# The exponential of the decay mask issued one half step earlier in a gated delta network

**Trace summary.** One profiled execution on the slowest core, in us unless ns is written; L12 is line 12 of the kernel. 1 busy time (PEld: TensorE's weight loads), 2 busy tenths in 40 slices (PEclk: granted clock), 3 DMA queues, 4 the chain that ended last, 5 costly groups with the idle time before them and its releaser, 6 DMA issues. The chain is left out here.

```text
span 2472.2 us, 52277 instructions
## 1 busy us (share of the span) xinstructions
PE 2070.6 (84%) x20574; PEld 1504.6 (61%) x20574; DVE 1276.1 (52%) x2898; ACT 1000.8 (40%) x2476; POOL 391.1 (16%) x452
## 2 busy tenths in 40 slices
PE   7889989498824588999999999999999998857884
PEld 4533355387722466677767766777677767637773
DVE  4434344312223466776677667767776776430222
ACT  1113321132211355556655665566556664412221
POOL 2011100200020022122212221222122212220002
PEclk9969989599966699999999999999999999958997
DMA  2100001910011110111011101110111010063102
GB/s 93 43 2 1 1 20 32 317 39 26 22 46 42 22 27 16 35 23 32 19 36 23 32 19 36 23 32 19 36 23 32 19 27 10 10 229 119 31 22 62
DMA packets 153321, 105.05 MB, mean 42 GB/s; under 512 B 89489, under 2 KB 139937, under 8 KB 153089
## 3 DMA queue, kind: packets, MB, share of 16 engines
q1 hardware_dynamic: 147184, 88.81, 12.7%
q0 software_dynamic: 4176, 11.41, 1.4%
q10 hardware_dynamic: 1728, 1.57, 0.2%
HBM read 83.14 MB, written 18.61 MB: 41 GB/s over the span
## 5 line engine op out<-in xcount | busy, mean ns | idle before, releaser
L1552 PE MATMUL dn_ps<-xnT,dn_w 128*128 128x512 f32 x512 | 257.8, 629 | 32.5 <-DMA dn_w<-in_W_qkvz_dram 21.0
L1905 DVE SCALAR_TENSOR_TENSOR dn_cv<-dn_raw,dn_cw,dn_cv 128x1024 f32<-128x1024 f32 x192 | 270.5, 1409 | 1.2
L594 PE MATMUL g_ps<-g_w,xnT 128*128 (+1 forms) x736 | 166.1, 379 | 0.0
L583 PE MATMUL g_ps<-g_xT,g_w_now 128*128 128x128 f32 x960 | 119.2, 285 | 51.1 <-DVE g_w_now L690 51.1
L1552 PEld LDWEIGHTS dn_ps<-xnT,dn_w 128*128 128x128 f32 x512 | 90.5, 196 | 112.8 <-issue 98.5
L1697 PE MATMUL dn_ps<-dn_wout,dn_oT 128*128 128x256 f32 x512 | 149.8, 417 | 6.2 <-ACT dn_oT L1712 3.7
L1712 ACT ACTIVATE dn_kdk<-dn_ps,dn_cf 128x128 f32<-128x128 f32 x256 | 80.2, 364 | 179.9 <-PE dn_ps L1592 179.8
L517 ACT ACTIVATE xnT<-g_ps,g_b_now 128x128 f32<-128x128 f32 x240 | 68.6, 368 | 208.5 <-PE g_ps L583 208.5
L583 PEld LDWEIGHTS g_ps<-g_xT,g_w_now 128*128 128x128 f32 x960 | 114.3, 199 | 62.2 <-issue 62.2
L594 PEld LDWEIGHTS g_ps<-g_w,xnT 128*128 128x128 f32 x736 | 136.4, 190 | 16.7
L1712 ACT ACTIVATE dn_raw<-dn_ps 128x512 f32<-128x512 f32 x128 | 76.5, 598 | 143.2 <-PE dn_ps L1552 143.2
(11 more groups left out here) (297 smaller groups left out, 4387.0 us busy)
## 6 DMA issues: line engine op xcount, KB each, us to landing
g_w<-in_fc_dram SPq DMA_DIRECT2D x32, 1024.0 KB, 14.2
dn_w<-in_W_qkvz_dram SPq DMA_DIRECT2D x16, 768.0 KB, 4.6
dn_x<-dn_cum_rows SPq DMA_DIRECT2D x32, 256.0 KB, 4.0
ys_rows<-g_ys SPq DMA_DIRECT2D x46, 128.0 KB, 1.7
g_xs<-xs_rows SPq DMA_DIRECT2D x34, 128.0 KB, 2.2
dn_wout<-in_W_out_dram SPq DMA_DIRECT2D x16, 256.0 KB, 2.8
xs_rows<-f_zeros POOLq DMA_DIRECT2D x23, 128.0 KB, 2.9
f_gate<-in_gateT_dram SPq DMA_DIRECT2D x16, 128.0 KB, 2.2
```

The source lines that it names most:

```text
L583: last = pe.matmul(h_b[2 * (i % 2) + half][:, q * P:(q + 1) * P], of(k, f), xT[i % 2][:, k, :], start=(k == 0), stop=(k == KD - 1))
L594: last = pe.matmul(y_b[i % 2][:, 0:D], hT[i % 2][:, f, :], of(f), start=(f == 0), stop=(f == NF - 1))
L1552: mm = pe.matmul(to, w[:, k, W_COL[u] * P:(W_COL[u] + 1) * P], m.xnT[:, k, b * T:(b + 1) * T], start=(k == 0), stop=(k == KD - 1))
L1905: ins = nc.vector.scalar_tensor_tensor(out=cv[:, u], in0=raw[:, u, :, tap:tap + T], scalar=cw[:, g, tap:tap + 1], in1=cv[:, u], op0=ALU.mu ...
```

**Timings so far.**

- median of 3 runs: 2479.31 us (2473.95 to 2485.05)
- profiled execution, its own time: 2473.95 us
- its span: 2472.2 us
- mean granted TensorE clock: 0.918
- PE busy: 2070.6 us (84%)
- DVE busy: 1276.1 us (52%)
- ACT busy: 1000.8 us (40%)
- POOL busy: 391.1 us (16%)
- Exp of the mask (L1780): 16 times, 1.06 us each, first at 792.8 us, last at 2023.1 us
- mask multiply on GpSimd (L1841): 16 times, 2.43 us each (median)

**Task.**

```python
g = jnp.cumsum(g.reshape(Bq, H, nc, chunk_size), axis=-1)
decay_mask = jnp.exp(jnp.clip(g[..., :, None] - g[..., None, :], -30.0, 30.0))
decay_mask = decay_mask * jnp.tril(jnp.ones((chunk_size, chunk_size), jnp.float32))
attn = -(jnp.einsum('bhcid,bhcjd->bhcij', k_beta, k) * decay_mask)   # strictly lower part
...
def chunk_step(state, c):
    ...
    intra = jnp.where(mask_upper1, 0.0, qk * dm_c)
    v_prime = v_c - jnp.einsum('bhld,bhde->bhle', kcd_c, state)
    inter = jnp.einsum('bhld,bhde->bhle', q_c, state) * ge_c[..., None]
    out = inter + jnp.einsum('bhij,bhjd->bhid', intra, v_prime)
    new_state = state * gel_c[..., None] + jnp.einsum('bhld,bhle->bhde', k_c * kd_c, v_prime)
    return (new_state, out)
```

**Modification.** The step "exps" is gone from the list of steps, and its work on ScalarE (table load and Exp) and on GpSimd (the multiply by the strict mask) is done in the step "caps". In `head_order`, "caps" stands in the slot before "update" and "turn" of the last chunks, and "exps" stood in the slot after them; in `whole_order` it stood two slots after "caps", and in `prepare_order` directly after it. No arithmetic, tile or wait is changed.

```diff
-    yield from ONE("rows", "caps", "exps")
+    yield from ONE("rows", "caps")
...
-        PO(3, 0) + TP2(1, 0), PO(3, 1) + TP2(1, 1) + ONE2("caps"), ONE2("exps") + TP2(1, 2) + several2("silu")("k0")]
+        PO(3, 0) + TP2(1, 0), PO(3, 1) + TP2(1, 1) + ONE2("caps"), TP2(1, 2) + several2("silu")("k0")]
...
-        PR(0, "A") + ONE("rows"), PR(1, "C"), PR(2, "C") + TP(0, 0, 1), PR(3, "A") + ONE("caps"), TP(0, 2, 3) + TP(1, 0), ONE("exps") + TP(1, 1, 2) + several("silu")("k0")])
+        PR(0, "A") + ONE("rows"), PR(1, "C"), PR(2, "C") + TP(0, 0, 1), PR(3, "A") + ONE("caps"), TP(0, 2, 3) + TP(1, 0), TP(1, 1, 2) + several("silu")("k0")])
...
         (ScalarE)
-                elif name == "exps":
+                elif name == "caps":
                     wait(act, "X_r", kh + 1)
                     wait(act, "C_e", kh * 4)
                     wait(act, "st_r", kh)
                     nc.scalar.activation(ex[:], x0[:], ACT.Exp).then_inc(s_["E_x"], 1)
...
         (GpSimd)
-                if name == "exps":
+                if name == "caps":
                     wait(pool, "E_x", kh + 1)
                     wait(pool, "C_e", kh * 4)
                     nc.gpsimd.tensor_tensor(nbs[:], over_head(strict), ex[:], ALU.mult).then_inc(s_["st_r"], 1)
```

**Outcome.** The edit cost 1.0% of the run time.

| | before | after |
|---|---|---|
| median | 2476.97 us (2473.95 to 2485.05, 4 runs) | 2503.73 us (2503.28 to 2504.63, 4 runs) |
| profiled execution, its span | 2472.2 us | 2499.9 us |
| mean granted TensorE clock | 0.918 | 0.911 |
| PE busy | 2070.6 us | 2083.6 us |
| DVE, ACT, POOL busy | 1276.1, 1000.8, 391.1 us | 1274.3, 999.6, 414.3 us |

The ratio is 1.0103 (95% interval 1.0078 to 1.0129): 26.8 us slower. TensorE, VectorE and SyncE issue the same instructions in the same order as before; ScalarE and GpSimd do the same instructions in another order.

A forecast was written before the change was run, and what follows sets the result against it. TensorE was taken to bound the kernel at each head's end; 2.65 - 1.06 - 0.25 = 1.3 us a head, times 15, gives 20 us, about 18 after the recurrence, on 2479: 2497 us, range 2480 to 2514 us.

The forecast's parts named there:

- The Exp can't start when it is issued: End of each head, ScalarE: table load done by 1362.75, then a wait for VectorE's clip until 1364.25; Exp ends near 1365.3.
- The projection waits about 3.3 us instead of 0.7: TensorE's projection behind the bank A copies starts about 2.65 us later, once a head, 15 times.
- Counting nothing for GpSimd: GpSimd's multiply moves ahead of the head's last gating, whose result is wanted several microseconds later; counted as no cost.
- Part is given back by a later wait for ScalarE: TensorE's 1.06 us wait 8 us later and 0.25 us of smaller waits absorb delay; 1.3 us a head stay.
- 20 us for the delay: The 1.3 us a head that stay on TensorE, times 15 heads.
- likeliest loss of 18 us: The 20 us less a few that the recurrence behind may take back, on 2479 us.

**Why the prediction was right: one delay a head on ScalarE's queue, and a step on the clock that was left out.**

The prediction was 2497 us in a range of 2480 to 2514 us, slower; the measured medians were 2503.73 against 2476.97 us. The main cause of the loss is ScalarE's order. With the Exp issued ahead of the copies that free PSUM bank A, TensorE's next projection waits 3.27 us a head instead of 0.71, which lengthens the head, and in most heads TensorE's granted clock falls to half in or behind that gap. At full clock the delay is 0.99 us a head; the falls cost 1.09 us a head more than they did before, on average.

**The Exp can't start when it is issued.** The prediction had the table load fill ScalarE's gap and ScalarE then stand 1.5 us for VectorE's clip. The trace after shows the stand: 1.52 us at its longest, 19.8 us in 13 waits. With VectorE's clip issued ahead of the residual add and the tap before it, and the Exp still early, the stand went, the projection's waits fell from 45.5 to 26.0 us in all, and the kernel took 2467.64 us, 0.29% below the kernel before (the clip's move without the early Exp was not run). So what made the change a loss is that the Exp was issued ahead of the copies before its input was ready, not that it was issued ahead of them.

**The projection waits about 3.3 us instead of 0.7.** Measured: 3.27 us in 13 of the 15 heads. The Exp's move on ScalarE alone gave 2500.94 us with the same 45.5 us of waits; the multiply's move on GpSimd alone gave 2474.43 us, 1.0007 times the kernel before (0.9992 to 1.0022). Counting nothing for GpSimd was right. With the changed order kept, but this projection put into the other bank, the kernel took 2479.53 us, 1.0027 times the kernel before: the release of the bank is the path by which most of the loss arrives.

**Part is given back by a later wait for ScalarE.** The prediction kept 1.3 us of 2.65 a head. In heads where the clock stayed at full speed, the stretch from the last transposes to the next gate projection went from 20.09 to 21.08 us, so 0.99 us stayed of 2.56: the later wait of 1.06 us and about half a microsecond of others were absorbed. This term came out smaller than forecast, 15 us in all and not 20.

**The sum had no term for the clock.** This is the step that missed. The same stretch averaged 20.43 us before and 22.51 us after, 2.08 us more and not 0.99. The rest, 1.09 us a head or about 16 us, is the clock: it fell in 12 of 15 heads, against 3 before, at about 1.6 us in most of them and 2.6 us in four. With 6 throwaway matmuls in the gap, which shorten no delay (21.0 us a stretch), the clock stayed at 1.00 in every one of these stretches, and the kernel took 2480.20 us, 1.0024 times the kernel before (1.0007 to 1.0041), against 1.0103 with the gap left idle. That took away 21 of the 27 us. It removed every fall in these stretches, and the kernel before has three of its own, which cost it 5 us in all; counted against the kernel before, about half of the loss went by the clock. The other executions agree: the share of the clock that was not granted, times the span, was 224 us on average in five executions of the changed kernel and 206 us in 38 of the kernel before, an estimated 17 us for the clock.

The forecast landed in its range although its sum had 20 us for the delay and nothing for the clock, where there were 15 us and about 16 us by the stretches of one execution, of which the rest of the heads gave back 3.6; its likeliest loss of 18 us was a third short of the 26.8 us measured. That it landed there is owed to the width of the range and to a delay put too high, not to the sum.

What stays open is in which heads the clock falls. Each kernel has 13 heads with a gap of 3.27 us; it fell in 10 of them in the changed kernel and in 9 in the kernel with ScalarE's part alone, whose gaps and stretches at full clock are the same. No run shows what decides a single head.

The Trainium skill, "TensorE: Matmul & The Clock Gate", section "What's actually happening", says that the gate has two states, half and full rate, and that activity releases the throttle. The traces agree: the granted clock within a fall was 0.50, and filling the idle time with work kept it at 1.00 in all 15 stretches. The Trainium skill, "ScalarE: Activation LUTs", section "What ACT_TABLE_LOAD costs", gives 1283 ns for the load and about 1380 ns more for a drain. The load took 1283 ns here in all 15 cases; the drain is not seen: in the kernel with the clip first, the load started 0.02 us behind the copies and the Exp 0.01 us behind the load, so the switch cost about 1.3 us in all. The measurement decides.

**What to carry to other kernels.**

An instruction moved ahead in an in-order queue takes with it the wait for its own input, and everything behind it inherits that wait; read from the trace when the input is ready and when the engine gets there, and move the producer first. The same early Exp cost 27 us with its input 1.5 us late; with the clip moved ahead too, so that its input was ready, the kernel was 6 us faster than before. When a change opens an idle gap on a TensorE that is otherwise busy, price the gap twice, as delay and as the work behind it that may run at half clock.

**What the runs showed of the hardware that I had not expected.**

- A gap of 3.27 us on TensorE that lengthened a head by 0.99 us at full clock cost it, by the clock alone, another 1.6 us in 6 of 13 heads, 2.6 us in four and nothing in three. The half clock began 0.5 to 1.4 us after work had resumed in the six, and 1.3 to 1.5 us before it in the four. Gaps of about 1 us also had falls behind them, in 3 of 15 heads of the kernel before and in 6 of 15 of the kernel with GpSimd's part alone.
- VectorE and GpSimd slow each other. A convolution tap takes 1.28 us on VectorE, but 2.98 us where it started while GpSimd's mask multiply ran, in 14 heads before the change and in 14 after it. In all of these it ended 1.1 us behind the multiply's end, so it got through only about 0.2 us of its work beside it (an estimate from these numbers). A tap that was already running when the multiply started kept its 1.3 us, and there the multiply took longer instead: 3.16 us after the change, where the tap ran on for 0.95 us, against a median of 2.43 us before, where it ran on for 0.2 us. GpSimd's busy time rose from 391.1 to 414.3 us; with the multiply's move alone the kernel took 1.0007 times the kernel before, so none of it that shows was on the path.
